# Expert number loaded once per block inside the second layer, and a new order of the steps of a routed expert stage

**Trace summary.** One profiled execution on the slowest core, in us unless ns is written; L12 is line 12 of the kernel. 1 busy time (PEld: TensorE's weight loads), 2 busy tenths in 40 slices (PEclk: granted clock), 3 DMA queues, 4 the chain that ended last, 5 costly groups with the idle time before them and its releaser, 6 DMA issues. The chain is left out here.

```text
span 1085.7 us, 19476 instructions
## 1 busy us (share of the span) xinstructions
PE 839.6 (77%) x5724; PEld 579.0 (53%) x5724; DVE 700.4 (65%) x1515; ACT 526.8 (49%) x1574; POOL 308.7 (28%) x361
## 2 busy tenths in 40 slices
PE   4568889889889898898897869796843888788730
PEld 2235656566556566575665545354742666666630
DVE  3158888878698788777987864656731545444445
ACT  1146556556556465565565535356621555555510
POOL 2302212202113122122030004647773333333320
PEclk9979999889899998899998989797985999999975
DMA  6330422503404304224037207030001222222249
GB/s 220 95 94 25 117 60 54 133 26 75 128 11 114 97 30 127 57 63 126 22 99 164 75 1 231 4 131 19 24 26 40 65 69 64 74 69 64 64 158 340
DMA packets 78117, 93.75 MB, mean 86 GB/s; under 512 B 34815, under 2 KB 66728, under 8 KB 74810
## 3 DMA queue, kind: packets, MB, share of 16 engines
q1 hardware_dynamic: 68282, 76.68, 26.0%
q0 software_dynamic: 5504, 11.54, 3.0%
q10 hardware_dynamic: 4224, 4.19, 1.1%
HBM read 61.73 MB, written 30.67 MB: 85 GB/s over the span
## 5 line engine op out<-in xcount | busy, mean ns | idle before, releaser
L579 ACT ACTIVATE probs<-s_b,nmax 128x512 f32<-128x512 f32 (+3 forms) x512 | 263.2, 526 | 238.6 <-PE t_b L476 139.1
L652 DVE TENSOR_REDUCE nmax<-s_b 128x1 f32<-128x512 f32 (+3 forms) x512 | 216.8, 483 | 80.3 <-PE s_b L464 78.5
L661 DVE COPY probs_t<-t_b 128x512 f32<-128x512 f32 (+1 forms) x384 | 206.6, 592 | 1.8 <-PE t_b L476 1.1
L461 PE MATMUL s_b<-ks,qs 96*128 96x512 bf16 (+3 forms) x512 | 135.8, 318 | 81.1 <-ACT probs L579 42.9
L476 PE MATMUL t_b<-ident,probs 128*128 128x128 f32 x1280 | 177.2, 290 | 1.5 <-DVE probs_t L661 1.5
L1352 PE MATMUL ebank<-ew_hi,split 128*128 (+1 forms) x624 | 135.5, 298 | 39.2 <-DVE split L1542 29.6
L476 PEld LDWEIGHTS t_b<-ident,probs 128*128 128x128 f32 x1280 | 151.3, 150 | 4.1 <-ACT probs L579 1.4
L461 PEld LDWEIGHTS s_b<-ks,qs 96*128 96x128 bf16 x512 | 51.3, 100 | 162.3 <-ACT probs L579 91.6
L1352 PEld LDWEIGHTS ebank<-ew_hi,split 128*128 128x128 f32 (+1 forms) x624 | 103.6, 192 | 61.6 <-issue 53.2
L1329 POOL DMA_INDIRECT yr_d<-arena x72 | 69.0, 959 | 151.7 <-DVE arena L1549 148.8
L579 ACT ACTIVATION_READ_ACCUMULATOR probs<-s_b,nmax 128x1 f32 x512 | 103.8, 203 | 0.0
(11 more groups left out here) (185 smaller groups left out, 1224.5 us busy)
## 6 DMA issues: line engine op xcount, KB each, us to landing
stack_d<-arena SPq DMA_DIRECT2D x16, 768.0 KB, 5.8
arena<-yr_d SPq DMA_DIRECT2D x16, 512.0 KB, 10.1
arena<-in_w_dram SPq DMA_DIRECT2D x9, 704.0 KB, 4.2
qs<-stack_d SPq DMA_DIRECT2D x16, 384.0 KB
ks<-stack_d SPq DMA_DIRECT2D x16, 384.0 KB
arena<-disp_d SPq DMA_DIRECT2D x36, 128.0 KB, 2.5
arena<-in_x_t_dram SPq DMA_DIRECT2D x8, 512.0 KB, 3.5
qs<-stack_d SPq DMA_DIRECT2D x16, 256.0 KB
```

Of the source, the lines that this page charges most:

```text
L461: nc.tensor.matmul(s_b[u][:, at:at + (qt + 1) * P], qs[:, h, qt * P:(qt + 1) * P], ks[:, h, 0:(qt + 1) * P], start=True, stop=False)
L579: nc.scalar.activation(probs[:, h % 2, UNIT_AT[u] + at:UNIT_AT[u] + at + n], s_b[u][:, at:at + n], ACT.Exp, bias=nmax[:, h % 2, qt:qt + 1] ...
L652: v.tensor_reduce(nmax[:, slot, qt:qt + 1], s_b[u][:, at:at + (qt + 1) * P], AX_X, ALU.max, negate=True).then_inc(max_ready, 1)
L661: v.tensor_copy(probs_t[:, (h // GH) % 2, h % GH, u * S:u * S + n], t_b[u][:, 0:n]).then_inc(turned_out, 1)
```

**Timings so far.**

- time, median of 3: 1093.21 us
- profiled execution: 1087.38 us, its span 1085.7 us
- busy PE, PEld, DVE, ACT, POOL: 839.6, 579.0, 700.4, 526.8, 308.7 us
- L1352, second layers, ebank<-ew_hi,split: x624, busy 135.5 us, 298 ns each
- L1352, second layers, ebank<-ew,split: x312, busy 88.5 us, 284 ns each
- L1329, scatter of a finished block: x72, busy 69.0 us
- L1549, scaling of a finished block: x72, busy 34.9 us, idle before 105.8 us
- L1476, copy of the transposed block: x72, busy 35.4 us, idle before 86.0 us

**Reference program.**

```python
def _expert(x, w1, b1, w3, b3, w2, b2):
    h = jax.nn.silu((x @ w1 + b1) * (x @ w3 + b3))
    return h @ w2 + b2
scores = jax.nn.softmax(xf @ gate_w.T, axis=-1)
_, idx = lax.top_k(scores + gate_b, K)              # K = 2, E = 8
w = jnp.take_along_axis(scores, idx, axis=-1)
rw = jnp.zeros((T, E)).at[jnp.arange(T)[:, None], idx].add(w)
h = jax.nn.silu((jnp.einsum('td,edh->teh', xf, w1) + b1) * (jnp.einsum('td,edh->teh', xf, w3) + b3))
oe = jnp.einsum('teh,ehd->ted', h, w2) + b2
y = jnp.einsum('te,ted->td', rw, oe)
z = _expert(xf, sw1, sb1, sw3, sb3, sw2, sb2)
return (y + z).reshape(shape)
```

**Change tried.** The second layer of block q loads, behind its sixth matmul, the expert number of block q+4 into a register that is kept for both layers of that block; the first four are loaded ahead of the loop. In step q TensorE now does the first layer of block q+2 and the row transpose of block q+3 ahead of the three transposes of block q, and the second layer of block q-1 behind them. ScalarE's order follows: gate copy, copy of the transposed block, copy of the turned rows, activation.

```diff
--- before.py
+++ after.py
@@ -1222,6 +1222,7 @@
     FW = FK * P
     RROWS = 3 * RING
     YRING = RING
+    AHEAD = 4
     NBACK = 4
     assert NBLK % RING == 0 and NT == B * NQ
 
@@ -1343,7 +1344,7 @@
                                                 zs[:, s * S:(s + 1) * S], start=True, stop=True)
                     last.then_inc(s_full, 1)
 
-            def layer2(n, hi, lo, e):
+            def layer2(n, hi, lo, e, amid=None):
 
                 since(pe, ey_ready, n - 1)
                 for c in range(FK):
@@ -1352,6 +1353,8 @@
                         last = nc.tensor.matmul(y_b(n), h(c, m),
                                                 w[0:m, bass.ds(e, 1), c, :].rearrange("p a n -> p (a n)"), start=c == 0 and i == 0,
                                                 stop=c == FK - 1 and i == 2)
+                    if c == 1 and amid is not None:
+                        expert_of(amid)
                 last.then_inc(ey_full, 1)
 
             def shared_second(s):
@@ -1364,8 +1367,10 @@
             pe.wait_ge(edge_ready, 3)
             shared_e = pe.value_load(shared_i[0:1, 0:1], min_val=0, max_val=NE)
 
+            expert = {}
+
             def expert_of(q):
-                return pe.value_load(blk_i[0:1, q:q + 1], min_val=0, max_val=NE)
+                expert[q] = pe.value_load(blk_i[0:1, q:q + 1], min_val=0, max_val=NE)
 
             def turn_rows(q):
                 pe.wait_ge(rows_in[(q // RING) % 3], 2 * 16 * (q // RROWS + 1))
@@ -1374,19 +1379,20 @@
                 nc.tensor.transpose(xt_b, rows[:, q % RROWS].rearrange("p a z -> p (a z)"), ident[:]
                                     ).then_inc(xt_full, 1)
 
-            def first_layer(q, e):
+            def first_layer(q):
                 pe.wait_ge(xt_ready, q + 1)
                 since(pe, prod_ready, q - 1)
                 for half in range(2):
                     last = nc.tensor.matmul(bank[2 * half + q % 2][:, 0:F], rows_t[:, q % 2, :],
-                                            wst[:, bass.ds(e, 1), half * F:(half + 1) * F
+                                            wst[:, bass.ds(expert[q], 1), half * F:(half + 1) * F
                                                 ].rearrange("p a n -> p (a n)"), start=True, stop=True)
                 last.then_inc(ug_full, 1)
 
-            def second_layer(q, e):
+            def second_layer(q):
                 pe.wait_ge(ht_lo, q + 1)
                 layer2(NT + q, lambda c, m: hid_hi[0:m, q % 2, c * P:(c + 1) * P],
-                       lambda c, m: hid_lo[0:m, q % 2, c * P:(c + 1) * P], e)
+                       lambda c, m: hid_lo[0:m, q % 2, c * P:(c + 1) * P], expert.pop(q),
+                       q + AHEAD if q + AHEAD < NBLK else None)
 
             shared_first(0)
             for s in range(B):
@@ -1396,12 +1402,18 @@
 
             pe.wait_ge(blk_ready, 1)
             pe.wait_ge(s_prod, FK * B)
+            for q in range(AHEAD):
+                expert_of(q)
             turn_rows(0)
             turn_rows(1)
-            first_layer(0, expert_of(0))
+            first_layer(0)
             turn_rows(2)
-            first_layer(1, expert_of(1))
+            first_layer(1)
             for q in range(NBLK):
+                if q + 2 < NBLK:
+                    first_layer(q + 2)
+                if q + 3 < NBLK:
+                    turn_rows(q + 3)
                 pe.wait_ge(hid_ready, q + 1)
 
                 since(pe, ht_lo, q)
@@ -1409,13 +1421,9 @@
                     last = nc.tensor.transpose(ht_b[:, c * P:(c + 1) * P],
                                                hid[:, q % 2, c * P:(c + 1) * P], ident[:])
                 last.then_inc(ht_full, 1)
-                if q + 2 < NBLK:
-                    first_layer(q + 2, expert_of(q + 2))
-                if q + 3 < NBLK:
-                    turn_rows(q + 3)
                 if q > 0:
-                    second_layer(q - 1, expert_of(q - 1))
-            second_layer(NBLK - 1, expert_of(NBLK - 1))
+                    second_layer(q - 1)
+            second_layer(NBLK - 1)
 
 
         @block.scalar
@@ -1470,16 +1478,16 @@
             gate_copy(1)
             hidden(0)
             for q in range(NBLK):
+                if q + 2 < NBLK:
+                    gate_copy(q + 2)
                 act.wait_ge(ht_full, q + 1)
 
                 since(act, ey_full, NT + q - 1)
                 nc.scalar.activation(hid_hi[:, q % 2, :], ht_b, ACT.Copy).then_inc(ht_hi, 1)
-                if q + 2 < NBLK:
-                    gate_copy(q + 2)
+                if q + 3 < NBLK:
+                    turned(q + 3)
                 if q + 1 < NBLK:
                     hidden(q + 1)
-                if q + 3 < NBLK:
-                    turned(q + 3)
 
             for b in range(B):
                 act.wait_ge(fin_ready, b + 1)
```

**Outcome.** The edit saved 4.7% of the run time.

The changed kernel takes 1041.13 us (median of four runs, 1034.18 to 1047.99) against 1092.96 us before (1089.65 to 1095.94): a ratio of 0.953, interval 0.945 to 0.960. It is faster by 52 us. The profiled execution took 1037.18 us, its span is 1035.4 us, 50.3 us less than before.

What follows compares the result with a forecast made beforehand. TensorE was taken to bound the 72 routed steps: 2.86 us less stops of 0.47 and 0.2 gives 2.2, plus 0.2 for the load left, about 2.4 us. Gain 0.47 us x 70 = 33 us; predicted 1061 us, range 1045 to 1080.

Steps and rivals of the forecast that it cites:

- the engine: Routed steps: TensorE is nearly always at work, 24.2 of 30 us, against 15.0 for VectorE and 15.9 for ScalarE.
- the wait: At L1542, 29.6 us put down to VectorE's split: a coincidence in time; the expert number's load stands there.
- The other engines, the dispatch, the gathers and the clock: VectorE (1.4 us) and ScalarE (1.5 us) fit in a step; dispatch before, gathers behind and clock 1.00 stay unchanged.
- the bare step: A routed step without either expert-number stop: 2.86 - 0.47 - 0.2 = 2.2 us.
- the stop ahead of the second layer: Before L1352, at an expert-number load: matmuls stop for 0.47 us, the weight load for 0.75 us.
- that ahead of the first: Before L1381, at an expert-number load: matmuls stop for an estimated 0.2 us, the weight load for 0.28 us.
- the remaining load: The one load left per block, behind six matmuls and three transposes: shows about 0.2 us, making a step about 2.4 us.
- The feared case: One load within an accumulation holds TensorE some 1.0 us at most: step 3.1 to 3.2 us, kernel about 1112 us.

**Why the prediction missed: what one load costs, and which idle time was read.**

**The cause of the gain.** A load of an expert number occupies TensorE's own sequencer, which hands over no matmuls in that time (0.65 us from the load to the sequencer's next instruction in the trace), and in this kernel the second load of a step cost all of that, 0.71 us; taking it away from the 72 steps gave the 52 us. With one load per block and the old order of steps the kernel took 1039.4 us, with the new order and two loads 1092.9 us, with both parts 1041.1 us, against 1093 us before. So the change is its single load; the new order of first layer, row transpose and transposes has no share that these runs can show, and neither has the place of the load amid the second layer, since behind it the load gave 1038.6 us.

**Right: the engine and the wait.** The forecast was that TensorE limits the stage, that the loads stop it, and that the wait which the profile put down to VectorE's split is a coincidence in time. The code showed the last: that split's semaphore had been satisfied one step earlier. After the change the same wait reads 0.2 us in place of 29.6 us, though the code still waits for the same semaphore; with one load per block and the old order of steps it reads 0.2 us too. The other engines, the dispatch, the gathers and the clock (1.00 from 850 us on, before and after) did as forecast: the scatters' 71 intervals shrank by 50.6 us and the span by 50.3 us.

**Wrong: the size of the stops, and so the bare step.** The forecast took 0.47 us for the stop ahead of the second layer and an estimated 0.2 us for that ahead of the first, and from these a bare step of 2.86 - 0.67 = 2.2 us. With one number used for all blocks, so without a load per block, the step is 1.837 us (1019.7 us for the kernel) with TensorE busy for 29.99 of 30 us, so the two stops were 1.02 us together. The 0.47 us were the idle time of the matmul part, counted from the end of a matmul that overlaps its successor and whose end the profile models; matmuls of 0.28 us start every 0.12 us there. The weight load's own idle times in the same step, 0.75 and 0.28 us, add up to 1.03 us, which is the measured cost. The better number stood in the rows read before the forecast and was passed over: with 0.75 us in place of 0.47 us the same sum gives 53 us and a kernel of 1040 us. The Trainium skill, "Perfetto Trace Analysis", section "Per-engine timelines", says that the profiler estimates the end of a matmul from its size and an SBUF delay instead of observing it. The trace agrees that idle time counted from such an end can be short: 0.47 us of matmul idle stands beside 0.75 us of weight-load idle for the same stop.

**Wrong: what the remaining load would show, and so the gain.** The forecast gave the load that is left 0.2 us on top of 2.2 us, a step of 2.4 us and a gain of 0.47 us per step, 33 us. It shows 0.305 us, together with the register instructions that hang on its number, on top of 1.837 us; the step is 2.142 us and the gain 0.713 us, 51 us. The mechanism was right, and the term that failed is the 0.47 us of the stop that was won: it was too small by a third. The 1061 us (1093 us less the 33 us is 1060 us) and the lower bound of 1045 us were both too high for the measured 1041 us.

**What was not seen: the sequencer's time as a whole.** The stop of 0.28 us ahead of the first layer and that of 0.75 us ahead of the second were treated as belonging to their own loads. They belong to one sum: with one load per block the sequencer has 0.73 us for the load and twelve more instructions of some 0.12 us, 1.42 us, and these 2.15 us are the measured step, longer than the 1.84 us that the matmuls need. With 0, 1 and 2 loads per step the step was 1.84, 2.14 and 2.87 us: the first load hides 0.4 us of its 0.73 us beneath matmuls handed over before, the second hides nothing. Putting six instead of three TensorE operations between the two loads changed the division of the weight load's stops (from 23.8 and 51.5 us to 38.1 and 34.4 us) but not the time. Widening the first layer by 320 columns per step was free (step 2.135 us), since its matmuls filled the stops that were there. The Trainium skill, "Perfetto Trace Analysis", section "Sequencer Loop", says that the sequencer pushes an engine instruction into a queue, and starts to execute a control instruction itself. This trace agrees, with the load's 0.30 us and its register work of 0.15 us on the sequencer's own track while matmuls handed over before still run.

**Spare time of the sequencer is lost at semaphores.** With a load for every other block alone each load still cost 0.37 us (step 2.020 us), although on average the sequencer had, by an estimate from the steps with one and two loads, less than 1.78 us of work per step, below the 1.84 us of the matmuls. The trace of that kernel shows why: in each step without a load the sequencer passes its waits for VectorE's product, ScalarE's copy and VectorE's split 0.03 to 0.04 us after their semaphores are set, so it stands still there and does not get further ahead.

**What stays open.** No run moved these waits, so how much of a load a longer lead would hide is not shown. No run kept the register instructions and left out the load alone, so the 0.305 us are not divided between them; by an estimate the 1.42 us of sequencer work would fit in the 1.84 us of the matmuls, and the load would make the whole difference.

**The feared case.** That a load within an accumulation holds TensorE for its whole length and makes a step of 3.1 us did not come: the load's 0.30 us and its register work ran while matmuls handed over before were still being worked through, and 0.22 us of stop remained there.

**What to carry to other kernels.**

- Count what an engine's instruction stream does itself, loads of numbers into registers above all, as work of the engine: here 0.73 us for each load and some 0.12 us for each wait or register instruction, beside 0.12 us for a matmul. Load such a number once and keep it in a register for all that need it; where it then stands mattered little.
- To find the bare work of a stage, run it once with the suspected instructions left out (here 1.84 us for a step of 2.86 us), and count in the trace what else went with them: here eight register instructions per step. To size a stop of TensorE from a trace, take the weight load's idle time, not the idle time behind a matmul: it read 1.03 us per step where 1.02 us were measured, though only 0.24 us after the change, where 0.305 us were measured.
- A wait whose named releaser was, by the code, satisfied a step earlier is no wait; look at what the sequencer did in that time.

**What the runs showed of the hardware that was not expected.**

- Matmul work can be free while the sequencer is the limit: 320 columns more per step changed the kernel from 1041.1 us to 1040.2 us, within the scatter of either.
- Spacing of two loads within a step did not matter: a step of 2.855 us with three TensorE operations between them, 2.872 us with six.
- TensorE's sequencer does not keep its spare time: with a load in every other step 0.37 us of each still showed, as in the steps between it passed its waits only 0.03 to 0.04 us after their semaphores were set.
- A register that holds the same number all along saves more than its load: the eight instructions per step that made addresses of it were gone too.
